# A macaron block on one core: attention's value matmuls in pairs of tiles, first scores regrouped, and some set-up work moved

## The chip, the cores and the metric

The kernel runs on one core of a Trainium2 chip. The metric is the device time of one execution in microseconds (us): the median of 3 runs. Engines are called as in the profile: PE (matrix), PEld (its weight loads), DVE (vector), ACT (scalar), POOL (GpSimd), SP (its queue issues the DMAs).

## The reference

The input x is 8 sequences of 256 tokens with 256 features. Six blocks follow each other, each on the layer-normed x:

```python
x = x + 0.5 * ffn(ln(x))      # ternary weights, 1024 hidden, gelu
x = x + attn(ln(x))           # 16 heads of 16, rotary positions, softmax
x = x + 0.5 * ffn(ln(x))      # the same weights
x = x + 0.5 * gate(ln(x))     # argmax of 626 scores picks a row of a pool, or keeps x
x = x + retention(ln(x))      # 16 heads, decay, causal, group norm, silu gate
x = x + 0.5 * gate(ln(x))
```

Attention computes `softmax(q k^T / 4) v` for each head. Retention computes `(q k^T * decay) v` for t >= s, normalises each head's 16 outputs and multiplies by `silu(x w_g)`.

## The kernel before

Ten stages run in one program (`SCHEDULE`): ffn 0, project 0, attend, output 0, ffn 1, gate 0, project 1, retain, output 1, gate 1. Each goes over 8 batches (`b`, one sequence of 256 tokens, buffers by `p = b % 2`). All weights and x stay in SBUF. Every engine has its own hand-written order of instructions; engines meet at counting semaphores, and an engine takes its instructions in order. `pipeline_by_two(eng, step, lead)` unrolls the first `lead` steps and the last ones and loops over the rest; `unrolled` has no loop.

**Attend.** The 16 heads lie as 8 pairs in two halves of 64 rows (e = 0 low, e = 1 high). For the softmax's maximum the scores are made once with tokens as rows: a "first" is two matmuls (`first_half`, L582 to 591), i = 0 and 1, of 64 rows into PSUM bank e (0 or 1). DVE reduces a first with one instruction (`maxima`, L1446); first f waits for `max_done` of first f - 2, the one before in its bank (L587). A batch has 16 firsts. The maxima are split into three bf16 parts (`max_parts`), turned on PE (`turn_max`, L713) and kept by ACT in `mT`. Then the scores are made a second time, turned: unit u = 2q + j holds quad q of heads and key tile j, four `turned_score` (L721) and four `less_max` (L728) matmuls into banks 2 + 2j and 3 + 2j. ACT takes the exponential of a unit (L1051) into `probs[q % 2]`. `values` (L691) multiplies one key tile of a quad with v: 8 instructions, fp32 in two passes, four column groups; both key tiles add up in bank 6 + q % 2, ACT keeps the sum (`keep_heads`), PE turns it back (`turn_heads`, L667), and DVE divides by the row sums (L1542, L1544). In PE's step each unit interleaves two firsts of a later batch with its own matmuls, and the values of one key tile stand behind it; `turn_heads` stands behind units 3 and 5, `turn_max` behind unit 6. Batch 0 has four extra firsts, one behind each of units 4 to 7; before the loop stand four firsts of batch 1, `hold_clock` (matmuls on ones whose result is not used) and a wait for the last rotation (`multiplied`).

**Retain.** `scores_T` makes for a quad three blocks of 128 x 128 x 4 heads: (0,0), (0,1), (1,1), each with `rs_done`. DVE multiplies the two diagonal ones by the causal mask (L1572), ACT copies the middle one (L1090). `weigh` multiplies with v (L691). PE turns the heads, DVE keeps them (L1578), ACT squares them (L1095), DVE sums (L1583) and ACT takes the root (L1099).

**Seams.** `attention_setup(r)` reduces the largest weight of q and k (L1295), PE spreads it (`spread_max`), and `scale_tables(r)` scales the rotary table (L1310 to L1318). For r = 1 the scaling runs in ffn 1 (PE b = 5, DVE b = 6), the reduction in output 0. `centre_values` takes the mean out of each head of v's weights (L1303 to L1305), on DVE in output 0. DVE's `normalise` of the first two batches of project 1 stands at the end of the gate's steps 6 and 7; PE's `turn_next` waits for it. In the last gate POOL gathers rows for a batch and then adds those of the batch before (L1947). At the start DVE norms two batches, makes the low part of xn (`low`, L1379) and quantises w1 in four parts, and `up` on PE waits for both.

## Time and profile before

| | |
|---|---|
| three runs | 595.67, 596.74, 597.25 us; median 596.74 |
| profiled execution | 596.35 us, of which the span is 594.5 |
| busy in the span | PE 533.1 (90%), PEld 393.1, DVE 456.7 (77%), ACT 354.2 (60%), POOL 236.0 (40%) |
| instructions | 12790 |
| stages on PE, start in us | ffn 0: 15, project 0: 87, attend: 146, output 0: 256, ffn 1: 277, gate 0: 345, project 1: 389, retain: 450, output 1: 520, gate 1: 542 |

The page splits the span by engine, by 40 slices and by line. Timelines list merged runs of instructions with their start and length and, in brackets, the idle time before and the engine that ended it. A matmul's length includes its way through the array, so spacings of starts say more than lengths.

### The profile page before, as it was taken

How to read it: one execution, taken by the hardware profiler on the slowest of the kernel's cores; microseconds unless marked ns; L12 is line 12 of the kernel's file. 1: busy time of each engine (PE TensorE's matmuls, PEld its weight loads, DVE VectorE, ACT ScalarE, POOL GpSimd, SP SyncE). 2: the span in 40 equal slices, each digit the busy share in tenths (PEclk: the TensorE clock that was granted, in tenths of full speed). 3: DMA queues.
4: the chain of work that ended last, by engine and by line, in shares of the span. 5: the costliest groups of instructions: out<-in, count | busy, mean ns of one | idle time of the engine just before them, and what ended most of it. 6: DMA issues, size and time to landing. Idle time of an engine off the chain costs nothing. (4 is left out here: it accounts for less than half of the span.)

```text
span 594.5 us, 12790 instructions
## 1 busy us (share of the span) xinstructions
PE 533.1 (90%) x4584; PEld 393.1 (66%) x4584; DVE 456.7 (77%) x1027; ACT 354.2 (60%) x610; POOL 236.0 (40%) x265
## 2 busy tenths in 40 slices
PE   2699999997999999889899799899999999889992
PEld 1588888775444444477788676578887666677761
DVE  4998887877888886165888869976656889876985
ACT  3757735432777777824877448755446655522883
POOL 2144423464443111002322226743435466661675
PEclk9989999997999999999999999999999999999997
DMA  7700001755510000001000001113556100010233
GB/s 251 260 1 1 0 3 48 186 142 143 154 43 3 1 2 1 2 6 61 1 0 1 2 10 45 53 35 88 145 143 166 29 3 2 1 44 2 63 102 119
DMA packets 41988, 35.12 MB, mean 59 GB/s; under 512 B 3408, under 2 KB 38608, under 8 KB 41936
## 3 DMA queue, kind: packets, MB, share of 16 engines
q1 hardware_dynamic: 40400, 30.22, 18.2%
q0 software_dynamic: 1536, 4.20, 2.4%
q8 instruction: 33, 0.54, 0.4%
q14 instruction: 19, 0.16, 0.1%
HBM read 15.53 MB, written 2.10 MB: 30 GB/s over the span
## 5 line engine op out<-in xcount | busy, mean ns | idle before, releaser
L1446 DVE TENSOR_REDUCE mx<-ps 128x2 f32<-128x512 f32 x128 | 82.0, 684 | 11.3 <-PE ps L588 10.0
L1051 ACT ACTIVATE work<-ps,small 128x1024 f32<-128x1024 f32 x64 | 71.0, 1116 | 27.3 <-PE ps L728 26.5
L691 PE MATMUL ps<-work,vaug 128*32 128x256 f32 (+1 forms) x1024 | 68.1, 361 | 6.8 <-DVE vouts L1544 5.5
L562 PE MATMUL ps<-late,stacks 128*128 128x256 f16 x512 | 63.4, 280 | 10.5 <-DVE stacks L1388 10.5
L1759 POOL TENSOR_TENSOR rstd<-ve,powers 128x2 f32<-128x2 f32 x24 | 17.2, 716 | 125.7 <-DVE ve L1340 125.7
L542 PE MATMUL ps<-late 128*128 128x256 f16 x512 | 60.7, 278 | 4.9 <-issue 2.7
L946 ACT ACTIVATE stacks<-ps,b1s 128x256 f32<-128x256 f32 x128 | 51.3, 469 | 20.1 <-PE ps L542 17.0
L562 PEld LDWEIGHTS ps<-late,stacks 128*128 128x128 f16 x512 | 51.1, 100 | 18.2 <-DVE stacks L1388 6.7
L611 PE MATMUL ps<-turned_x,wqk 128*128 128x256 f32 x256 | 60.6, 382 | 0.7 <-ACT turned_x L928 0.7
L542 PEld LDWEIGHTS ps<-late 128*128 128x128 f16 x512 | 50.0, 100 | 14.7 <-issue 6.9
L1388 DVE SCALAR_TENSOR_TENSOR stacks<-stacks,small 128x1024 f16<-128x1024 f32 x32 | 48.9, 1527 | 14.1 <-ACT stacks L954 13.6
L611 PEld LDWEIGHTS ps<-turned_x,wqk 128*128 128x128 f32 x256 | 47.0, 190 | 7.7 <-issue 1.2
L721 PE MATMUL ps<-stacks 64*128 64x256 f16 x256 | 47.8, 278 | 0.0
L588 PE MATMUL ps<-stacks 64*128 64x256 f16 x256 | 43.2, 280 | 5.1 <-DVE mx L1446 5.1
L1572 DVE TENSOR_TENSOR work<-ps,mT 128x512 f32<-128x512 f32 x64 | 41.7, 678 | 7.8 <-PE ps L810 7.5
L1827 POOL TENSOR_TENSOR ropes<-turn,ropes 128x1024 f16<-128x1024 f32 x16 | 34.2, 2138 | 33.2 <-ACT ropes L988 33.2
L728 PE MATMUL ps<-mT,late 64*128 64x256 bf16 x256 | 47.1, 275 | 0.0
L1939 POOL DMA_INDIRECT work<-in_rows,safe x32 | 31.6, 989 | 34.9 <-issue 21.7
L1759 POOL TENSOR_TENSOR kept_rstd<-ve,powers 128x2 f32<-128x2 f32 x24 | 19.2, 800 | 63.6 <-DVE ve L1340 63.6
L691 PEld LDWEIGHTS ps<-work,vaug 128*32 128x32 f32 x1024 | 24.1, 108 | 30.6 <-issue 15.3
L1488 DVE TENSOR_TENSOR turn<-ps,table 128x1024 f32<-128x1024 f32 x16 | 19.6, 1224 | 28.2 <-PE ps L611 28.2
L889 PE MATMUL ps<-late,turned_x 128*128 128x313 f32 x128 | 38.5, 428 | 0.8 <-issue 0.8
(156 smaller groups left out, 1167.0 us busy)
## 6 DMA issues: line engine op xcount, KB each, us to landing
stacks<-ropes SPq DMA_DIRECT2D x128, 128.0 KB, 2.7
table<-in_c_tables SPq DMA_DIRECT2D x4, 512.0 KB, 7.9
out_x<-x SPq DMA_DIRECT2D x7, 256.0 KB, 2.1
x<-in_L_attn_x SPq DMA_DIRECT2D x1, 1536.0 KB, 13.4
wqkv<-in_L_attn_w_qkv SPq DMA_DIRECT2D x2, 768.0 KB, 6.6
stacks<-in_w1T SPq DMA_DIRECT2D x2, 512.0 KB, 6.6
stacks<-in_w2T SPq DMA_DIRECT2D x1, 1024.0 KB, 10.0
vouts<-in_gatewT SPq DMA_DIRECT2D x1, 626.0 KB, 4.0
```

Source lines behind the costliest of these rows:

```text
L542: m = nc.tensor.matmul(bank(1 + q, 2, T)[:, f2, :], w1q[:, k, ft * P:(ft + 1) * P], xx[:, p, k, :], start=(i == 0), stop=(i == 2 * KT - 1))
L562: m = nc.tensor.matmul(bank(5 + p, TT, D)[:, j, :], hx[:, p, ft, j * P:(j + 1) * P], w2q[:, ft, :], start=(ft == 0 and hx is hh), stop=(ft ...
L588: m = nc.tensor.matmul(bank(base + e, 2, T)[:, i, :], stack[rows, b, pair, 0, j * P:(j + 1) * P], stack[rows, b, pair, 1, :], start=True, ...
L611: m = nc.tensor.matmul(bank(1 + 2 * p + which, KT, T)[:, c, :], wqk[:, k, which, c, :], xT[:, p, k, :], start=(k == 0), stop=(k == KT - 1))
L691: m = nc.tensor.matmul(to[32 * g:32 * g + 32, cols], vaug[:, p, j, h, :], rhs, start=(j == 0), stop=(j == TT - 1), tile_position=(0, 32 * g))
L721: nc.tensor.matmul(bank(2 + 2 * j + e, 2, T)[:, s, :], stack[rows, b, 2 * q + s, 1, j * P:(j + 1) * P], stack[rows, b, 2 * q + s, 0, :], s ...
L728: return nc.tensor.matmul(bank(2 + 2 * j + e, 2, T)[:, s, :], minus[rows, 8 * e + 2 * q + s, :], mT[rows, p, :], start=False, stop=True)
L946: m = nc.scalar.activation(hf[:, p, ft, :], bank(1 + q, 2, T)[:, f2, :], ACT.Gelu, bias=b1s[:, ft:ft + 1], scale=1.0 / XN_SCALE)
L1051: nc.scalar.activation(probs[:, q % 2, j], ps[:, 2 + 2 * j:4 + 2 * j, :].rearrange("p a (b n) -> p (a b) n", b=2), ACT.Exp, scale=sc(S_SCA ...
L1388: V.scalar_tensor_tensor(out=hl[:, p, fs, :], in0=hf[:, p, fs, :], scalar=sc(H_SCALE), in1=hh[:, p, fs, :], op0=ALU.mult, op1=ALU.subtract ...
L1446: V.tensor_reduce(mx[:, p, j, 8 * e + pair:8 * e + pair + 2], bank(base + e, 2, T), AX.X, ALU.max).then_inc(max_done, 1)
L1572: V.tensor_tensor(probs[:, q % 2, j, :, 0:P], bank(3 * (q % 2) + 2 * j, 4, P), causal.unsqueeze(1).to_broadcast([P, 4, P]), ALU.mult).then ...
```

## The change

Attend: odd units become plain (`plain_unit`: eight matmuls, no firsts), the values of both key tiles of a quad follow them, then `turn_heads` where there is one, and then two firsts (`two_firsts`). Even units stay. In batch 0 unit 0 has no firsts inside and each even unit has two extra firsts behind it (`FIRSTS_IN_FIRST`); before the loop two firsts stand in place of four, and the clock-holding matmuls are regrouped (4, then `turn_max`, then 10). Retain: the third block is now the middle one, one DVE instruction masks both diagonal blocks, and ACT copies and squares the turned heads from PSUM. Seams: the second `scale_tables` goes to output 0 (PE and DVE step 2, bank 5), `centre_values` to POOL ahead of output 0, `normalise` of project 1's first batches to the front of the gate's steps, the last gate's add of batch 5 ahead of the gathers of batch 6, the first `low` behind the first quantised part, and w1 is loaded and summed in halves of k instead of columns. The feed-forward loop on PE unrolls two steps instead of one. Cut to its core:

```diff
 PART_SLOTS = ((1, 1), (0, 2), (1, 2), (0, 3))
...
             for half in range(2):
-                sp.dma_start(w1raw[:, :, w1_half(half)], w1_d[:, :, w1_half(half)]).then_inc(in_w1[half], 16)
...
                     if following(b) and not (isinstance(b, int) and b == 0):
...
+                pipeline_by_two(pe, step, lead=2)
...
                 stack_landed(pe, 0, 1)
-                for f in range(4):
-                    if f == 2:
-                        hold_clock(5, 6)
-                        turn_max(0, 0)
+                for f in range(2):
                     for i in range(2):
                         first_half(1, f, i, 0)
-                hold_clock(5, 6)
+                hold_clock(4, 6)
+                turn_max(0, 0)
+                hold_clock(10, 6)
                 pe.wait_ge(multiplied, 3 * NB)
...
-                    begun = 4 if b == 0 else FIRSTS_AHEAD
+                    begun = 2 if b == 0 else FIRSTS_AHEAD
...
+                    def first_unit():
+
+                        pe.wait_ge(mT_ready, 1)
+                        for g in (2, 0, 1, 3):
+                            turned_score(0, 0, 0, g)
+                            m = less_max(0, 0, 0, g)
+                        m.then_inc(st_done, 1)
+
+                    def plain_unit(q):
+
+                        wait(pe, exp_done, b * 8 + 2 * q)
+                        for s in range(2):
+                            for e in (1, 0):
+                                turned_score(b, q, 1, 2 * e + s)
+                            for e in (1, 0):
+                                m = less_max(p, q, 1, 2 * e + s)
+                        m.then_inc(st_done, 1)
+
+                    def two_firsts():
+
+                        low_first, high_first = first(), first()
+                        for i in range(2):
+                            low_first(i)
+                            high_first(i)
+
                     def unit(u):
                         q, j = u // 2, u % 2
+                        if b == 0 and u == 0:
+                            return first_unit()
+                        if j == 1:
+                            return plain_unit(q)
                         low_first, high_first = first(), first()
...
                             unit(u)
-                            if b == 0 and u >= 8 + 4 - FIRSTS_AHEAD:
+                            for _ in range(FIRSTS_IN_FIRST[u] if b == 0 and u % 2 == 0 else 0):
                                 extra = first()
                                 for i in range(2):
                                     extra(i)
-                            if u >= 2:
-                                values(b, p, (u - 2) // 2, 0, (u % 2,))
+                            if u >= 2 and u % 2 == 1:
+                                values(b, p, u // 2 - 1, 0)
                         if preceding(b):
-                            if u < 2:
-                                values(b - 1, 1 - p, 3, 0, (u,))
+                            if u == 1:
+                                values(b - 1, 1 - p, 3, 0)
                             elif u in (3, 5):
                                 turn_heads(b - 1, 1 - p, 0, (u - 3) // 2)
+                        if u % 2 == 1 and present(b):
+                            two_firsts()
                         if u == 1 and not present(b):
                             turn_out(0, 0, 0)
...
-                    for i, (kj, tj) in enumerate(((0, 0), (0, 1), (1, 1))):
+                    for i, (kj, tj) in enumerate(((0, 0), (1, 1), (0, 1))):
...
-                            wait(pe, masked, b * 8 + (2 * q - 2))
+                            wait(pe, masked, b * 4 + (q - 1))
...
-                    pe.wait_ge(masked, b * 8 + (2 * q + 2))
+                    pe.wait_ge(masked, b * 4 + (q + 1))
...
+                        weigh(b, p, 1)
                     if preceding(b):
                         turn_heads(b - 1, 1 - p, 1, 1)
                     if present(b):
-                        weigh(b, p, 1)
                         scores_T(b, p, 3)
...
+                    if r == 0 and b == 2:
+                        spread_max(1)
...
-                    act.wait_ge(rs_done, b * 12 + (3 * q + 2))
+                    act.wait_ge(rs_done, b * 12 + (3 * q + 3))
                     act.wait_ge(pv_done, b * QUADS + (NB * QUADS + q - 1))
-                    nc.scalar.activation(probs[:, q % 2, 0, :, P:T], bank(3 * (q % 2) + 1, 4, P), ACT.Copy).then_inc(copied, 1)
-
-                def square(b, p, j):
-
-                    act.wait_ge(heads_kept, b * 2 + (j + 1) + START)
-                    nc.scalar.activation(ysq[:, j], yc[:, p, j], ACT.Square).then_inc(squared, 1)
+                    nc.scalar.activation(probs[:, q % 2, 0, :, P:T], bank(3 * (q % 2) + 2, 4, P), ACT.Copy).then_inc(copied, 1)
+
+                def keep_turned_heads(b, p, j):
+
+                    act.wait_ge(o_turned, b * 2 + (2 * NB + j + 1) + START)
+                    if j == 0:
+                        wait(act, gated, b - 1)
+                    turned_heads = bank(7, H, 32)[:, :, 0:HD]
+                    nc.scalar.activation(yc[:, p, j], turned_heads, ACT.Copy)
+                    nc.scalar.activation(ysq[:, j], turned_heads, ACT.Square).then_inc(heads_kept, 1)
 
...
+                    if preceding(b):
+                        keep_turned_heads(b - 1, 1 - p, 0)
+                    if present(b):
                         keep_heads(b, p, 0, 1)
-                    if present(b):
                         past(b, 2)
+                        keep_heads(b, p, 1, 1)
                     if preceding(b):
-                        square(b - 1, 1 - p, 0)
-                    if present(b):
-                        keep_heads(b, p, 1, 1)
+                        keep_turned_heads(b - 1, 1 - p, 1)
+                    if present(b):
                         past(b, 3)
-                    if not present(b):
+                        keep_heads(b, p, 2, 1)
+                    else:
                         first_keep_out(1)
-                    if preceding(b):
-                        square(b - 1, 1 - p, 1)
-                    if present(b):
-                        keep_heads(b, p, 2, 1)
...
             for half in range(2):
-                absolute_sum(w1raw[:, :, w1_half(half)], over1[:, :, w1_half(half)], in_w1[half], (8, 10)[half])
...
-                gelu_scales()
                 for b in range(2):
                     normalise(0, b, b)
-                low(0, 0)
+                gelu_scales()
                 dve.wait_ge(totalled, 1)
                 threshold(bank(7)[:, 0:1])
                 for q in range(FT // 2):
                     quantize_w1(q)
+                    if q == 0:
+                        low(0, 0)
...
+                link(V.tensor_reduce(sc(23), bank(7 - 2 * r)[:, 0:P], AX.X, ALU.max))
...
                         add(b - 1, 1 - p)
...
-                    if isinstance(b, int) and b == (NB - 1, NB - 2)[r]:
-                        scale_tables(r)
+                    if r == 0 and isinstance(b, int) and b == NB - 1:
+                        scale_tables(0)
...
-                maxima(1, 1, 0, 4)
+                maxima(1, 1, 0, 2)
...
-                        maxima(b + 1, 1 - p, 4 if isinstance(b, int) and b == 0 else FIRSTS_AHEAD, 16)
+                        maxima(b + 1, 1 - p, 2 if isinstance(b, int) and b == 0 else FIRSTS_AHEAD, 16)
...
+                def mask(b, q):
+
+                    dve.wait_ge(rs_done, b * 12 + (3 * q + 2))
+                    dve.wait_ge(pv_done, b * QUADS + (NB * QUADS + q - 1))
+                    units = ps[:, 3 * (q % 2):3 * (q % 2) + TT, :].rearrange("p j (g n) -> p j g n", g=4)
+                    V.tensor_tensor(probs[:, q % 2, :, :, 0:P], units,
+                                    causal.unsqueeze(1).unsqueeze(1).to_broadcast([P, TT, 4, P]), ALU.mult).then_inc(masked, 1)
...
                 def variance(b):
                     for j in range(TT):
-                        dve.wait_ge(squared, b * 2 + (j + 1))
+                        dve.wait_ge(heads_kept, b * 2 + (j + 1) + START)
...
-                        if present(b):
-                            mask(b, i // 2, i % 2)
                         if two_back:
                             refine(b - 2, p, i)
+                        if present(b) and i < 2:
+                            mask(b, i)
                     if two_back:
                         refine(b - 2, p, 4)
-                    if preceding(b) and present(b - 1):
-                        keep_heads(b - 1, 1 - p, 0)
-                    if present(b):
-                        mask(b, 2, 0)
-                        mask(b, 2, 1)
-                    if preceding(b) and present(b - 1):
-                        keep_heads(b - 1, 1 - p, 1)
-                    if present(b):
-                        mask(b, 3, 0)
-                        mask(b, 3, 1)
+                    if present(b):
+                        mask(b, 2)
+                        mask(b, 3)
                     if preceding(b) and present(b - 1):
                         variance(b - 1)
...
-                        centre_values()
+                        scale_tables(1)
...
+                        for _, next_l in next_norm("gate", r) if b in (NB - 2, NB - 1) else ():
+                            dve.wait_ge(xn_ready, next_l * NB)
+                            dve.wait_ge(turned, next_l * NB + b + 1 - NB)
+                            normalise(next_l, b + 2 - NB, p)
...
-                        for _, next_l in next_norm("gate", r) if b in (NB - 2, NB - 1) else ():
-                            dve.wait_ge(turned, next_l * NB)
-                            normalise(next_l, b + 2 - NB, p)
...
+                wv = wqkv[:, :, 2 * D:].rearrange("p k (h d) -> p k h d", h=H)
+                ws, wm = (t[:].rearrange("p (k h) -> p k h", k=KT) for t in (wsum, wmean))
+                pool.wait_ge(in_att1, 16 * 3)
+                G.tensor_copy(ws, wv[:, :, :, 0]).then_inc(centre_step, 1)
+                for d in range(1, HD):
+                    pool.wait_ge(centre_step, d)
+                    G.tensor_tensor(ws, ws, wv[:, :, :, d], ALU.add).then_inc(centre_step, 1)
+                pool.wait_ge(centre_step, HD)
+                G.tensor_scalar(wm, ws, -1.0 / HD, 0.0, ALU.mult, ALU.add).then_inc(centre_step, 1)
+                pool.wait_ge(centre_step, HD + 1)
+                G.tensor_tensor(wv, wv, wm.unsqueeze(3).to_broadcast([P, KT, H, HD]), ALU.add).then_inc(values_centred, 1)
...
+                    early = last_of_all(b + 1, r)
+                    if early:
+                        add(b - 1, 1 - p)
                     if present(b):
                         gather(b, p)
-                    if preceding(b) and not last_of_gate(b - 1):
...
+                    if r == 0:
+                        centre_values()
```

## Rows read from the trace of the kernel before

**Rows 1.** Busy time by stretch; columns in its first line; attention's start, a steady batch, retention.

```profile
core 0: us, PE busy (x) PEld busy (x) DVE busy (x) ACT busy (x) POOL busy (x), PEclk, DMA share, GB/s
449.00:519.00 70.00, 64.64 (x999) 46.26 (x998) 61.62 (x140) 41.40 (x89) 39.12 (x34) 1.00 0.14 34
144.00:160.40 16.40, 15.16 (x163) 8.08 (x161) 12.46 (x21) 10.58 (x12) 6.54 (x9) 0.84 0.39 91
200.90:214.50 13.60, 12.79 (x174) 6.34 (x170) 11.46 (x21) 10.37 (x14) 1.97 (x6) 1.00 0.01 1
```

**Rows 2.** Waits of PE: us in total, times, longest.

```profile
PE ps L562 <- DVE stacks L1388: 10.5, 4, 4.8
...
PE ps L691 <- DVE vouts L1544: 5.5, 14, 0.5
...
PE ps L667 <- ACT turned_x L1038: 3.3, 5, 1.0
```

**Rows 3.** PE in order of time: start, us, what; a steady batch.

```profile
199.59 0.28 PE L588 MATMUL ps<-stacks 64*128 64x256 f16 x1
...
199.71 0.27 PE L588 MATMUL ps<-stacks 64*128 64x256 f16 x1
...
201.36 0.28 PE L588 MATMUL ps<-stacks 64*128 64x256 f16 x1
...
201.90 0.64 PE L691 MATMUL ps<-work,vaug 128*32 128x256 f32 x8
202.47 0.28 PE L588 MATMUL ps<-stacks 64*128 64x256 f16 x1
```

**Rows 4.** DVE in order of time, the same batch.

```profile
200.01 2.62 DVE L1446 TENSOR_REDUCE mx<-ps 128x2 f32<-128x512 f32 x4 [0.28 <-PE ps L588]
```

**Rows 5.** The page's groups: busy, mean ns | idle before; first-score maxima.

```profile
L1446 DVE TENSOR_REDUCE mx<-ps 128x2 f32<-128x512 f32 x128 | 82.0, 684 | 11.3 <-PE ps L588 10.0
```

**Rows 6.** PE in order of time, the end of attention.

```profile
251.40 1.07 PE L691 MATMUL ps<-work,vaug 128*32 128x256 f32 x16
```

**Rows 7.** Order of time, PE and DVE: attention's start and batch 1.

```profile
137.23 1.38 PE L496 MATMUL ps<-ones 128*128 128x128 f32 x10
...
140.18 1.27 DVE L1491 TENSOR_TENSOR turn<-ps,table 128x512 f32<-128x512 f32 x2
...
143.23 2.50 PE L496 MATMUL ps<-ones 128*128 128x128 f32 x10
...
160.43 0.28 PE L588 MATMUL ps<-stacks 64*128 64x256 f16 x1
```

**Rows 8.** Order of time, all engines: the end of the second feed-forward net.

```profile
326.60 1.91 PE L562 MATMUL ps<-late,stacks 128*128 128x256 f16 x16
...
330.33 0.28 DVE L1310 TENSOR_REDUCE small<-ps 128x1 f32<-128x128 f32 x1
...
334.10 1.15 ACT L954 ACTIVATE stacks<-stacks,small 128x1024 f16<-128x1024 f32 x1
...
339.09 2.42 PE L562 MATMUL ps<-late,stacks 128*128 128x256 f16 x16 [3.36 <-DVE stacks L1388]
...
342.15 2.69 PE L562 MATMUL ps<-late,stacks 128*128 128x256 f16 x16
```

**Rows 9.** Order of time: the first output projection.

```profile
265.53 0.66 PE L703 MATMUL ps<-ident,turned_x 128*128 128x128 f32 x4
...
267.47 0.81 POOL L1759 TENSOR_TENSOR rstd<-ve,powers 128x2 f32<-128x2 f32 x1 [31.23 <-DVE ve L1340]
```

**Rows 10.** Order of time: from the first gate to the second projection.

```profile
378.72 0.72 POOL L1759 TENSOR_TENSOR rstd<-ve,powers 128x2 f32<-128x2 f32 x1
...
386.31 0.66 PE L490 MATMUL ps<-ident,turned_x 128*128 128x128 f32 x4 [2.35 <-DVE turned_x L1348]
```

**Rows 11.** Order of time: the last add of POOL.

```profile
589.76 1.27 POOL L1947 TENSOR_TENSOR x<-x,work 128x512 f32<-128x512 f32 x1
```

**Rows 12.** Order of time: the start.

```profile
12.45 0.69 DVE L1379 SCALAR_TENSOR_TENSOR late<-ps,late 128x512 f16<-128x512 f32 x1 [1.43 <-ACT late L932]
```

39 lines of the change are left out of this document (13 added, 26 removed).

## The prediction

> **What bounds the kernel now.** I read the busy time by stretch first, then PE, DVE and ACT in order of time inside each stretch that the diff touches, then the waits of PE. Attention is the longest stage. A batch of it takes some 13.6 us, with PE busy 12.79 and DVE 11.46 of them, ACT 10.37 [rows 1]: PE bounds it, with DVE close behind. The clock is at its upper level (1.00) there, and 0.84 in the first stretch, after a pause of PE. PE's waits on others are few: the groups to see are the weighted sums of the feed-forward net behind DVE L1388, the values behind L1544, and the head transposes of retention behind ACT L1038 [rows 2]; a single long one is the transpose of [rows 10]. So a microsecond taken from PE, or from a wait of PE, is a microsecond of the whole, and so is one added.
>
> **Attention, the loop over units.** Now each of 8 units of a batch issues eight turned scores and max terms with four first-score matmuls between them, and behind it eight value matmuls. First scores go to two PSUM banks, 0 and 1, low and high by turns; `first_half` (L587) lets one start only when DVE has reduced the one before it in the same bank (L1446). After the change even units are as before, odd ones have no firsts, then come 16 value matmuls, then four first-score matmuls (a low and a high first), and *at once* the next even unit with its own low and high first. Four firsts come together, for two banks.
>
> The pieces, from a steady batch [rows 3]. An even unit runs from 199.59, its second low half starts at 199.71. In the odd unit behind it the high first waits until 201.36, values start at 201.90, the next unit at 202.47 (eight values cost 0.57). A pair of units takes 202.47 - 199.59 = 2.88. From the start of the high first to the values it is 0.54: four more pairs of matmuls on the two halves of the array at some 0.108, 0.43, and 0.11 for the change to another kind. DVE starts 200.01 - 199.71 = 0.30 behind the second half of a first, and four maxima take 2.62, one 0.68 [rows 5], so they start (2.62 - 0.68) / 3 = 0.65 apart [rows 4]; the wait of 201.36 ends 0.03 behind the second maximum's end, 200.01 + 0.65 + 0.68 = 201.34. 16 values on end take 1.07 busy where 8 take 0.64 and 0.57 to the next instruction, so 1.00 against 2 x 0.57 [rows 3, 6].
>
> The new pair of units, with the four extra matmuls at 0: their second halves start at 0.11, both maxima follow, from 0.41 to 1.09 and 1.06 to 1.74. The even unit would start at 0.22 but its low first waits until 1.12, its high first until 1.77 (+0.03). From the high first to the end of the even unit 0.43, the odd unit 0.43, the change 0.11, values 1.00: 1.77 + 1.97 = 3.74. Against 2.88 that is **+0.86 a pair**. The two maxima of the even unit end by 3.1, so DVE then waits; a division (L1542 and L1544, some 0.8 with its gap) fits from 1.74 to 2.5, ahead of the values at 2.74, and so the wait of the values for it goes: 5.5 / 14 = 0.39 [rows 2], twice a batch, less where values follow. A batch: 4 x 0.86 - 0.72 + about 0.1 for the extra change at `turn_max` = +2.8. Batches 1 to 5: **+14.1**. ACT has 10.37 a batch [rows 1] and is never last.
>
> Batch 6 has firsts in its first half only: two stalls, +1.7, and the values of unit 5 then wait for a division queued behind the last maximum, about +1.3; against it the pairs without firsts save (2 x (0.54 + 0.57) = 2.22 against 0.43 + 0.54 + 1.00 = 1.97), and the wait for L1544 goes. I take +0.7; batch 7 is bound by ACT already, -0.2. Together **+0.5** (0 to 1.5).
>
> **Attention, its start.** Before, the last multiplication ends at 140.18 + 1.27 = 141.45, but PE has two more firsts and then ten clock-holding instructions of 0.25 each (143.23 to 145.7) to do; PE had been idle and the ten take 2.50 where ten earlier ones take 1.38 [rows 7]. After it, 20 such instructions follow `turn_max` at 139.2, and at 0.125 each they end at 141.9, so the first unit starts at about 142.2 in place of 145.67 and at the upper clock. But 22 firsts now fall into batch 0 in place of 20, in bursts of six between value groups: pairs then cost, by the same steps, 1.77 + 0.43, 1.1 more for the two extra firsts (each behind the maximum before it), 0.43 + 0.11 + 1.00 = about 4.8, for three pairs, from a start at 144.7 (the maxima of four firsts behind the first unit). Batch 1 then starts at 144.7 + 14.5 + 0.3 for `turn_max` + 1.12 = 160.6 against 160.43 [rows 7]. **+0.2** (-2 to +2). Attention in all: +14.8.
>
> **The second layer's table scaling, moved out of the feed-forward net.** `scale_tables(1)` is on DVE from 330.33 to 333.08; behind it stand the norm and L1388 of the last batch. PE waits 3.36 until 339.09 and then runs at its lower level: 2.42 and 2.69 where 16 take 1.91 at the upper one [rows 8]. Without it ACT's last high half (334.10 + 1.15 = 335.25) is last, DVE's L1388 ends at 336.6, PE starts there: -2.4, with a pause of 0.9 in which I expect no fall of the clock: (342.15 + 2.69) - 339.09 = 5.75 against 1.91 + 0.6 + 1.91 = 4.4, -1.4. **-3.8** (-2 to -4.2). It comes back in the output projection: in step 2, DVE has now the centring until 265.06, PE's next transpose waits for the copy behind it and starts at 265.53 [rows 9]; the scaling takes 2.75 from 263.5, so that copy starts at 266.3. **+1.2** (0.8 to 1.6); PE is continuous behind it, so nothing takes it back. PE's `spread_max` stands where PE waits for DVE anyway. The centring becomes 18 POOL instructions at the end of attention; POOL waits 31.23 there, until 267.47 [rows 9], so 0, and at some 0.3 to 0.5 each 6 to 9 us if that cover were gone.
>
> **First norm of the next projection.** Its `normalise` stands at 385.53 behind all of the maxima and indices of a batch, and PE's transpose waits 2.35 for it. Its root is there at 378.72 + 0.72 [rows 10], so in front of L1669 it runs at 381.5 and PE goes on. DVE's maxima of that batch come 0.8 later, where ACT waits for a gather anyway. **-2.2** (-1 to -2.5). **Last adds:** POOL adds batch 5 before the gathers of batch 6 and so before those of batch 7, not between them; the gathers of batch 6 come 0.9 later but the last add 0.6 earlier. **-0.6** (-1.3 to +0.5) [rows 11].
>
> **Retention.** Two masks become one instruction of twice the size, and the kept heads go to ACT. DVE gains, but PE is the bound: busy 64.64 of 70 us [rows 1]. Its waits (3.3 for ACT L1038 [rows 2]) come from ACT's root behind DVE's variance; the mask starts 0.25 later and ends 0.2 later. **-0.7** (-2.5 to +1.5).
>
> **Start.** The first `low` moves behind the first quantisation. Before, it ran in a wait for the total (12.45 to 13.14, total at 13.0); after, it adds its 0.68 ahead of PE's first matmul and ahead of DVE's chain [rows 12]. The weight halves are read in rows of 4 KB in place of 2 KB; with a gain of 0 to 0.8 in landing I take 0.25. **+0.4** (-0.3 to +0.7). The Trainium skill's "DMA: Bandwidth & Descriptors", in its table of figures at the top, has rows of 512 B and more at full rate; by it the longer rows bring nothing and the term would be +0.65. No row of before can tell.
>
> **Sum:** 14.8 - 3.8 + 1.2 - 2.2 - 0.6 - 0.7 + 0.4 = +9.1. The profiled execution took 596.35, the span 594.5 of it; the median of the three runs, 596.74, is 0.07% off. 596.74 + 9.1 = **605.8**.
>
> **Rivals.** (a) *The clock falls in attention*, 5 in 100. PE then pauses 0.9 and 0.3 to 0.5 in every pair. For it: the stretch at 0.84 after a pause; against it: pauses of this size in the steady batches left it at 1.00. At the lower level the 1.97 of matmuls of a pair takes up to twice as long; with half of 23 pairs so, 606 + 23 = 629. The Trainium skill's "TensorE: Matmul & The Clock Gate", section "A second HAM failure mode", says that short pauses between matmul groups can make the clock swing; that is this rival. (b) *The seams bring little*, 13 in 100: another engine is late in each of the places where a wait goes. The ACT and POOL starts [rows 8 to 10] speak against it. Half of -7.3 gone: 609.5. (c) *DVE hides the bursts*, 6 in 100, the other side: if the wait of the firsts were under 0.47 a pair, the saving of PE would show, as 2 x 0.57 - 1.00 in the values and three changes of kind at 0.11. Attention would fall to DVE's bound, 12.3 a batch, -6 and with the seams -12: 585. Against it: the two maxima alone are 1.33 long and nothing of PE but the firsts stands before them. (d) *It cancels*: batch 0 gains 2 from the earlier start and warm clock, retention 2.5, pairs lose only 0.5: 597, 6 in 100. Forecast: 70 in 100, own range 602 to 609.
>
> **How the numbers follow.** About 0.3% (1.8 us) is what can be told from no change. Faster: (c) and a little of (d), 0.07. Same: 0.05. Slower: 0.88. The range reaches into (b): 600 to 611.
>
> **What would show it.** In attention of the changed kernel: low and high firsts of even units waiting for L1446 at the start of every second unit, DVE idle twice a pair, a batch of 16.4 us with PE busy still some 12.5; the wait before the last L562 down from 3.36 to under 1; the L490 wait of 2.35 gone. A batch of attention under 14 us would refute the main step; a clock under 1.00 from batch 1 on would make it (a).

## The result and the profile after

The changed kernel takes **610.53 us** (median of 4, 610.19 to 610.83), the kernel before 596.20 in the same call (594.95 to 597.25): 1.024 of it, 95% interval 1.0226 to 1.0253. It is slower by 14.3 us. The profiled execution of after took 610.44 us, its span is 608.4.

The waits of PE in the changed kernel (us in total, times, longest; answers [rows 2]):

```profile
PE ps L586 <- DVE mx L1471: 22.0, 31, 0.9
PE ps L560 <- DVE stacks L1413: 5.2, 4, 1.6
PE ps L665 <- ACT turned_x L1068: 4.6, 5, 1.2
...
PE ps L689 <- DVE vouts L1569: 1.3, 1, 1.3
```

L586 is the first-score matmul (L588 before), L1471 DVE's maximum. The wait that tops the list stood at 5.1 us before; the weighted sums' wait for L1413 went from 10.5 to 5.2 and the values' wait for DVE's division from 5.5 to 1.3, as the change means it; the head transposes' wait for ACT rose from 3.3 to 4.6.

One pair of units of a steady batch, PE and DVE in order of time (answers [rows 3, 4]):

```profile
193.84 2.48 DVE L1471 TENSOR_REDUCE mx<-ps 128x2 f32<-128x512 f32 x4 [0.86 <-PE ps L586]
194.59 0.28 PE L586 MATMUL ps<-stacks 64*128 64x256 f16 x1 [0.78 <-DVE mx L1471]
...
195.19 0.28 PE L586 MATMUL ps<-stacks 64*128 64x256 f16 x1
...
196.16 1.07 PE L689 MATMUL ps<-work,vaug 128*32 128x256 f32 x16
197.16 0.39 PE L586 MATMUL ps<-stacks 64*128 64x256 f16 x4
...
197.59 1.89 DVE L1471 TENSOR_REDUCE mx<-ps 128x2 f32<-128x512 f32 x3 [1.27 <-PE ps L586]
198.34 0.28 PE L586 MATMUL ps<-stacks 64*128 64x256 f16 x1 [0.78 <-DVE mx L1471]
```

The even unit starts at 194.59 and again at 198.34: 3.75 a pair, where the forecast has 3.74 and before had 2.88. The two firsts behind the values (four matmuls) start at 197.16, the low first of the next unit waits until 198.34 and the high one another 0.6 (195.19 - 194.59), and DVE stands idle for 1.27 ahead of 197.59. Such a gap comes once a pair (0.86 to 1.85, 5.1 us in the batch), where the forecast had named two. The transposes of the maxima, one place in every batch, give the batch (first and last start; three batches' transposes, so two batches between them): (208.2 - 175.2) / 2 = 16.5 us, forecast 16.4.

```profile
L711 PE MATMUL ps<-identb,mparts x6: 219/224/230, 175.2 to 208.2; 128*128 128x128 bf16 x6
```

Busy time by stretch, as [rows 1] (retention, attention's start, one batch):

```profile
core 0: us, PE busy (x) PEld busy (x) DVE busy (x) ACT busy (x) POOL busy (x), PEclk, DMA share, GB/s
460.10:530.10 70.00, 64.00 (x991) 45.93 (x990) 54.64 (x86) 45.62 (x101) 38.55 (x34) 1.00 0.15 37
142.50:161.60 19.10, 14.78 (x161) 6.62 (x160) 14.11 (x24) 11.20 (x13) 8.77 (x10) 0.91 0.68 196
194.59:211.08 16.49, 12.95 (x170) 6.63 (x171) 11.11 (x21) 9.84 (x13) 1.97 (x6) 1.00 0.00 1
```

A batch holds the same work (PE 12.95 against 12.79, DVE 11.11 against 11.46) in 2.9 us more: both engines wait for each other by turns. The granted clock stays at its upper level, 1.00, with pauses of 0.8 in it: rival (a) is out. The forecast had set against it that pauses of this size left the clock at 1.00 in the steady batches of before, but the longest there were 0.5; it is this trace that shows it. The page named beside the rival, the Trainium skill's "TensorE: Matmul & The Clock Gate", section "A second HAM failure mode", speaks of short pauses that make the clock swing; the trace does not show that here.

The seams (order of time: the last weighted sums of the second feed-forward net; the output projection's third transpose; the two transposes between the first gate and the second projection, with the norm):

```profile
353.41 1.91 PE L560 MATMUL ps<-late,stacks 128*128 128x256 f16 x16 [1.21 <-DVE stacks L1413]
...
282.15 0.66 PE L701 MATMUL ps<-ident,turned_x 128*128 128x128 f32 x4 [1.21 <-DVE turned_x L1551]
...
391.22 0.60 PE L488 MATMUL ps<-ident,turned_x 128*128 128x128 f32 x4
...
396.40 0.60 PE L488 MATMUL ps<-ident,turned_x 128*128 128x128 f32 x4
```

The 3.36 of [rows 8] is 1.21, more than the 0.9 that was forecast, and the 16 behind it run in 1.91, so the clock did not fall; the scaling has come back as 1.21 in the output projection; the 2.35 of [rows 10] is gone.

Where the time went, by stretches between marks of PE (first matmul of the first projection, last turned score, first and last matmul of the second projection, end), each difference of two start times of the line view (attention's part holds the first projection too). Each row is one execution; "old" is as before the change, the loop is attention's:

| profiled execution | to proj. 1 | attention's part | to proj. 2 | proj. 2 | retention to end | span |
|---|---|---|---|---|---|---|
| before | 86.7 | 164.4 | 138.1 | 58.3 | 147.0 | 594.5 |
| after | 87.6 | 178.4 | 133.5 | 59.1 | 149.8 | 608.4 |
| old loop | 88.1 | 163.6 | 132.9 | 58.6 | 149.3 | 592.5 |
| old loop, old retention | 86.7 | 163.7 | 132.9 | 58.6 | 146.8 | 588.7 |
| mixed loop, old retention | 87.7 | 158.1 | 133.4 | 59.2 | 147.0 | 585.4 |

Attention's part is +14.0, the stretch with table scaling and norm -4.6, retention and what follows +2.8.

### The profile page after: what moved, and what is told of

The parts are those of the page before. It is cut to its first block and busy times, and to the rows that moved or that the text cites. A ratio compares the mean times of both kernels' runs of the same rounds, so it can differ in the third digit from the quotient of the medians.

```text
span 608.4 us, 12826 instructions
## 1 busy us (share of the span) xinstructions
PE 532.1 (87%) x4616; PEld 397.2 (65%) x4616; DVE 447.4 (74%) x976; ACT 356.3 (59%) x626; POOL 239.6 (39%) x283
## 5 line engine op out<-in xcount | busy, mean ns | idle before, releaser
L1471 DVE TENSOR_REDUCE mx<-ps 128x2 f32<-128x512 f32 x128 | 80.5, 682 | 35.6 <-PE ps L586 35.5
L1081 ACT ACTIVATE work<-ps,small 128x1024 f32<-128x1024 f32 x64 | 69.0, 1114 | 45.4 <-PE ps L726 45.3
L560 PE MATMUL ps<-late,stacks 128*128 128x256 f16 x512 | 61.0, 273 | 5.2 <-DVE stacks L1413 5.2
L689 PE MATMUL ps<-work,vaug 128*32 128x256 f32 (+1 forms) x1024 | 62.3, 361 | 2.8 <-DVE vouts L1569 1.3
L1413 DVE SCALAR_TENSOR_TENSOR stacks<-stacks,small 128x1024 f16<-128x1024 f32 x32 | 48.8, 1526 | 16.7 <-ACT stacks L984 16.6
L586 PE MATMUL ps<-stacks 64*128 64x256 f16 x256 | 37.3, 276 | 24.1 <-DVE mx L1471 22.0
L560 PEld LDWEIGHTS ps<-late,stacks 128*128 128x128 f16 x512 | 49.8, 98 | 11.8 <-issue 6.2
L1597 DVE TENSOR_TENSOR work<-ps,mT 128x1024 f32<-128x1024 f32 x32 | 38.7, 1213 | 12.9 <-PE ps L838 12.9
L586 PEld LDWEIGHTS ps<-stacks 64*128 64x128 f16 x256 | 10.8, 94 | 51.3 <-DVE mx L1471 37.9
L689 PEld LDWEIGHTS ps<-work,vaug 128*32 128x32 f32 x1024 | 27.8, 110 | 24.7 <-issue 9.6
L719 PE MATMUL ps<-stacks 64*128 64x256 f16 x256 | 41.2, 274 | 0.3 <-ACT work L1081 0.2
L726 PE MATMUL ps<-mT,late 64*128 64x256 bf16 x256 | 41.3, 273 | 0.0
```

The source lines that it names most:

```text
L560: m = nc.tensor.matmul(bank(5 + p, TT, D)[:, j, :], hx[:, p, ft, j * P:(j + 1) * P], w2q[:, ft, :], start=(ft == 0 and hx is hh), stop=(ft ...
L586: m = nc.tensor.matmul(bank(base + e, 2, T)[:, i, :], stack[rows, b, pair, 0, j * P:(j + 1) * P], stack[rows, b, pair, 1, :], start=True, ...
L689: m = nc.tensor.matmul(to[32 * g:32 * g + 32, cols], vaug[:, p, j, h, :], rhs, start=(j == 0), stop=(j == TT - 1), tile_position=(0, 32 * g))
L719: nc.tensor.matmul(bank(2 + 2 * j + e, 2, T)[:, s, :], stack[rows, b, 2 * q + s, 1, j * P:(j + 1) * P], stack[rows, b, 2 * q + s, 0, :], s ...
L726: return nc.tensor.matmul(bank(2 + 2 * j + e, 2, T)[:, s, :], minus[rows, 8 * e + 2 * q + s, :], mT[rows, p, :], start=False, stop=True)
L1081: nc.scalar.activation(probs[:, q % 2, j], ps[:, 2 + 2 * j:4 + 2 * j, :].rearrange("p a (b n) -> p (a b) n", b=2), ACT.Exp, scale=sc(S_SCA ...
```

## The experiments

Twelve kernels, each timed in 4 to 7 runs beside 11 or 12 of the kernel before (medians 596.45, 596.07 and 596.90 in the three calls). "Old" is as before the change.

| kernel | us | ratio to before, 95% |
|---|---|---|
| after, old attention loop | 593.42 | 0.9948 (0.9934 to 0.9962) |
| the same, old retention | 590.47 | 0.9897 (0.9882 to 0.9913) |
| after, firsts ahead of values | 593.31 | 0.9951 (0.9934 to 0.9969) |
| after, one first ahead | 600.16 | 1.0057 (1.0041 to 1.0072) |
| old loop, values paired | 601.08 | 1.0077 (1.0063 to 1.0091) |
| old loop and retention, masks in one | 593.09 | 0.9948 (0.9932 to 0.9963) |
| ..., heads on ACT | 591.37 | 0.9913 (0.9895 to 0.9930) |
| ..., old start | 590.79 | 0.9907 (0.9891 to 0.9923) |
| ..., old table scaling | 593.38 | 0.9956 (0.9942 to 0.9971) |
| ..., old norm | 592.60 | 0.9929 (0.9914 to 0.9944) |
| ..., late add | 590.37 | 0.9902 (0.9885 to 0.9918) |
| mixed loop, old retention | 586.83 | 0.9835 (0.9820 to 0.9849) |

**The attention loop alone.** `attend` of PE and DVE put back, all else as changed.

```diff
-                        if j == 1:
-                            return plain_unit(q)
...
-                        if u % 2 == 1 and present(b):
-                            two_firsts()
+                            if u >= 2:
+                                values(b, p, (u - 2) // 2, 0, (u % 2,))
```

> The changed kernel with the attention loop of before (PE and DVE, prologue too); all the seams, the start and retention stay as changed. Theory: the loop alone costs the change its time, as the stage marks of the two traces say (+14.6 us of attention), and all the rest together is worth -0.4: 610.5 - 14.6 = 595.9 us, no difference from before that can be told. Rival 1: the seams as I had predicted them, -5.7: 590.5. Rival 2: part of attention's loss is hidden or given back by later stages, so less comes back: 598 to 600.

593.42: 17.1 us come back, more than the 14.6 of my theory, and the rest of the change is worth 3.0, between my theory (0.4) and rival 1 (5.7). The marks show 14.8 of the 17.1 in attention's part, 0.5 in the second projection and 0.5 at the end; some 1 more is the distance of this profiled execution (594.32) from its median. Parts that cancel (0.5 less up to the first projection, 0.6 more up to the second) make up the rest. So the loop is the loss, more than all of it.

**Retention undone as well.**

> As the run with the attention loop of before, and retention of before as well (masks one by one, heads kept by DVE, squares by ACT, old order on PE). Theory: the new retention costs time, because ACT's copies of the heads and DVE's double mask lengthen the way from variance to root, on which PE's sums wait (waits of PE for ACT 4.6 in place of 3.3 in the trace, +2.2 us between the marks): 2 us less than the run with new retention, about 593.8 us. Rival: the +2.2 us arose in the output stage or by the later first copy, not in the loop: within 0.5 us of the other run.

590.47, 2.95 us less: the new retention costs. The last column of the table has 149.3 against 146.8.

**The order of firsts and values.** Nothing but the place and order of the four first-score matmuls of a pair of firsts changes. The 16 values on end and the plain odd units stay:

```diff
-                        for i in range(2):
-                            low_first(i)
-                            high_first(i)
+                        for each in (low_first, high_first):
+                            for i in range(2):
+                                each(i)
...
+                            if u % 2 == 1:
+                                two_firsts()
                             if u >= 2 and u % 2 == 1:
                                 values(b, p, u // 2 - 1, 0)
...
-                        if u % 2 == 1 and present(b):
-                            two_firsts()
```

> The changed kernel with the pair of first scores behind an odd unit put in front of its 16 value matmuls, each first whole (low, then high). Nothing is added or left out. Theory: the loss is DVE's two maxima standing bare between four firsts in a row; with values (1.0 us) between the two pairs of firsts the maxima run beside them. By the steps of the forecast: even unit's maxima 0.41 to 1.74, the pair waits until 1.12 and 1.77, its second half at 1.99, change 0.11, values 1.00: a pair of units 3.1 in place of 3.75, about -0.6 x 23 = -14: 597 us (595 to 601). Rival: the loss comes from the 16 values on end, or from units of different kinds, whatever the order of firsts: 609 to 611.

593.31, as fast as with the old loop, and 17.2 under the changed kernel: the order carries the whole loss, and neither the 16 values on end nor the plain units do. (The place of the pair and the order inside it change together; what each is worth alone was not tried.) The profiled execution is the longest of the six, 597.28, but its excess lies outside attention: attention's part takes 162.7 in it, 163.6 with the old loop. PE and DVE there, a pair with head transposes behind it:

```profile
196.40 0.39 PE L586 MATMUL ps<-stacks 64*128 64x256 f16 x2 [0.32 <-DVE mx L1471]
196.99 0.39 PE L586 MATMUL ps<-stacks 64*128 64x256 f16 x2 [0.21 <-DVE mx L1471]
197.31 1.07 PE L689 MATMUL ps<-work,vaug 128*32 128x256 f32 x16
```

```profile
195.66 2.48 DVE L1471 TENSOR_REDUCE mx<-ps 128x2 f32<-128x512 f32 x4
```

DVE runs four maxima on end, beside the odd unit and the values. PE's waits for the maxima are 6.1 us in all from 160 to 251 us of the trace, where the changed kernel has 17.7. It beat my 597, yet not by its steady batches: they take (199.7 - 171.0) / 2 = 14.35, 0.8 more than with the old loop. What makes it up stands at both ends: the transpose of batch 1's maxima starts 68.5 us behind the projection's first matmul (70.8 with the old loop), and from that of batch 7 to the last turned score it is 10.3 (11.6). That led to the last run.

**Half the dose.** The low first ahead of the values, the high one behind.

```diff
-                            two_firsts()
+                            one_first()
...
+                            if u % 2 == 1:
+                                one_first()
```

> The changed kernel with only the low one of the pair of first scores ahead of an odd unit's values, the high one behind them: half the dose between the changed kernel (610.5 us, a batch of 16.5) and the run with both ahead (593.3, a batch of 14.3). Theory: what costs is how many maxima stand bare between the firsts of neighbouring groups. The high first (second half at 0.11 behind the values) leaves one maximum, 0.41 to 1.09, before the even unit's high first, which without it would stand at 0.49: a wait of 0.63, then 0.43 and 0.43 for the units, 0.22 for the low first, 0.22 for two changes of kind, 1.00 for the values: 3.4 a pair of units against 3.2 and 3.75: 598 us (596 to 600). Rival: each first behind the values costs alike, half of the 17: 602.

600.16, just outside the theory's 596 to 600 and under the rival's 602. The view of the transposes for none and for half of the pair behind the values (that for all of it stands above):

```profile
L711 PE MATMUL ps<-identb,mparts x6: 219/224/229, 171.0 to 199.7; 128*128 128x128 bf16 x6
```

```profile
L711 PE MATMUL ps<-identb,mparts x6: 219/224/230, 186.5 to 217.3; 128*128 128x128 bf16 x6
```

Batches of 14.35, 15.4 and 16.5. In the steady batches the steps are nearly even (1.05 and 1.1). In the times they are not, 6.9 and 10.4 us, for the way from the transposes of batch 0's maxima to those of batch 1's takes 16.0, 16.1 and 18.6 us: the burst of extra firsts costs there only when both stand behind the values. So this run does not decide between the finer model of single maxima and "each first behind the values costs alike"; both say that the distance between firsts is what counts.

**Values paired, firsts everywhere.** Only the pairing, on the old loop:

```diff
-                            if u >= 2:
-                                values(b, p, (u - 2) // 2, 0, (u % 2,))
+                            if u >= 2 and u % 2 == 1:
+                                values(b, p, u // 2 - 1, 0)
```

> The run with the attention loop of before, and only the value matmuls of both key tiles together behind odd units; every unit keeps its two firsts among its turned scores. Theory: the value matmuls of the even unit were what stood between two pairs of firsts; without them the odd unit's low and high first wait until 1.12 and 1.77 behind the even one's maxima, then 0.54 to the values, 0.11 and 1.00: 3.3 a pair in place of 2.88, +0.4 x 23 = +9 to the run with the old loop, about 605 us. Rival: the pairing by itself gains what it takes out (0.14 a pair and a change of kind), -3 us, and only the firsts behind the values cost: 593 us.

601.08, 7.7 over the old loop (theory 9, rival -3). Its waits of PE for the maxima:

```profile
PE ps L586 <- DVE mx L1441: 15.7, 30, 2.6
```

With the old loop these waits are 0.4 us from 160 to 251 us of the trace, here 10.4. The pairing by itself is a loss, though it takes two changes of kind out of each pair of units and the values' wait for the division away: the values of the even unit were the spacer between two pairs of firsts. The changed kernel does this and also moves the odd unit's pair behind the values, straight ahead of the next unit's pair, so that nothing at all stands between these two.

**Retention, one part at a time.** First the two masks made one instruction, with the order of scores:

```diff
-                        if present(b):
-                            mask(b, i // 2, i % 2)
                         if two_back:
                             refine(b - 2, p, i)
+                        if present(b) and i < 2:
+                            mask(b, i)
```

> The run with retention of before, with the two masks of a quad made one instruction and the order of the scores that goes with it; heads stay on DVE. Undoing all of the new retention gave 2.95 us. Theory: the one mask can start only when two score groups are there and PE's weighted sums wait for its whole length of 1.21 us in place of two of 0.68 with the first begun earlier, which shortens DVE's idle time but not the path: most of the 2.95 is here, 592.5 us (591.5 to 593). Rival: all of it comes from the heads on ACT: 590.5 or below, since DVE is 3 us less busy.

Then the copy of the turned heads moved from DVE to ACT:

```diff
-                    V.tensor_copy(yc[:, p, j], bank(7, H, 32)[:, :, 0:HD]).then_inc(heads_kept, 1)
+                    nc.scalar.activation(yc[:, p, j], turned_heads, ACT.Copy)
+                    nc.scalar.activation(ysq[:, j], turned_heads, ACT.Square).then_inc(heads_kept, 1)
```

> The run with retention of before, with the turned heads copied by ACT in place of DVE (and its order of work); masks stay one by one. Theory of the one mask: little here, 590.5 to 591.5 us. Rival: ACT's copies (0.38 us) and squares stand in front of its copies of the weighted sums, on which PE waits, so the 2.95 us are here: 593 us or more.

593.09 and 591.37: the masks cost 2.6, the heads 0.9. Each ratio has some 0.9 us to either side, a difference of two some 1.3, so the heads are not told from nothing, and I did not follow them. The order of the score blocks goes with the masks, and was not priced apart. The trace shows no wait of PE for a mask, so what I had expected (its weighted sums waiting for the longer one) is not the reason. A better one shows in the order of time of DVE, ACT and POOL. With single masks (L1577 is the variance's scaling, L1099 ACT's root, L1585 the reciprocal, L1564 a mask, L1917 to L1923 POOL's four steps on the values):

```profile
476.08 1.27 POOL L1923 TENSOR_TENSOR vouts<-table,late 128x512 f32 x1 [0.26 <-POOL table L1921]
...
476.81 0.59 DVE L1577 TENSOR_SCALAR table<-table 128x32 f32<-128x32 f32 x1
477.43 0.23 ACT L1099 ACTIVATE table<-table 128x32 f32<-128x32 f32 x1 [0.95 <-DVE table L1577]
477.44 0.69 DVE L1564 TENSOR_TENSOR work<-ps,mT 128x512 f32<-128x512 f32 x1
...
478.05 0.34 DVE L1585 RECIPROCAL table<-table 128x32 f32<-128x32 f32 x1
...
480.73 1.06 POOL L1917 TENSOR_TENSOR table<-table 128x512 f32<-128x512 f32 x1 [2.20 <-DVE table L1599]
```

With the masks in one (POOL's last step is L1921 there, its first L1915):

```profile
478.29 0.74 DVE L1575 TENSOR_REDUCE table<-table 128x16 f32<-128x256 f32 x2
...
478.60 1.27 POOL L1921 TENSOR_TENSOR vouts<-table,late 128x512 f32 x1 [0.26 <-POOL table L1919]
...
479.06 0.85 DVE L1577 TENSOR_SCALAR table<-table 128x32 f32<-128x32 f32 x1
...
479.95 0.23 ACT L1099 ACTIVATE table<-table 128x32 f32<-128x32 f32 x1 [1.32 <-DVE table L1577]
...
480.21 0.35 DVE L1585 RECIPROCAL table<-table 128x32 f32<-128x32 f32 x1 [0.30 <-ACT table L1099]
480.48 1.18 DVE L1564 TENSOR_TENSOR work<-ps,mT 128x1024 f32<-128x1024 f32 x1
...
483.51 1.06 POOL L1915 TENSOR_TENSOR table<-table 128x512 f32<-128x512 f32 x1 [2.99 <-DVE table L1599]
```

Read it as a ring that goes round once a batch: L1577 ends, ACT takes the root, DVE refines it between the masks, POOL runs its four steps, and L1577 of the next batch ends just behind the last of them (477.40 against POOL's 477.35; 479.91 against 479.87). From L1577's end to POOL's first step it is 480.73 - 477.40 = 3.33 with single masks and 483.51 - 479.91 = 3.60 with the joined one: the mask that used to fill the wait for the root stands behind the reciprocal, DVE idles 0.30. In the other turns of the steady batches it is 3.19 or 3.20 and 3.58 to 3.61, 0.4 more. PE's head transposes wait for ACT, which has the root in its queue: 4.2 in place of 3.1 us; the rest of PE's loss lies in shorter gaps. From one clock-holding group to the fourth next (each opens a batch's weighted sums) it is 504.78 - 470.83 = 33.95 and 508.39 - 472.93 = 35.46, so 0.38 a batch, and with seven turns some 2.6. This is read from the two traces; no run changes the order around the root alone.

**The seams, one at a time,** each undone in the kernel with old loop and old retention (590.47). The start, then the table scaling, the norm, the last add:

```diff
-                    quantize_w1(q)
-                    if q == 0:
-                        low(0, 0)
+                low(0, 0)
```

> The run with attention loop and retention of before, and the start of before as well (W1 fetched in column halves, the first low half ahead of the quantisation). Theory: the new start is worth nothing by the marks (first projection matmul at 86.7 us in both profiles of 594.5 and 588.7), since what comes earlier waits 3.0 us for DVE's low half of the second batch: 590 to 591.2 us. Rival: my forecast's +0.4 for the new start was right or too low: 589.5 to 590.1. Other rival: landing earlier is a real gain that the clock's fall behind the 3.0 us pause hides in some runs only: 591.5 or more.

```diff
+                    if isinstance(b, int) and b == (NB - 1, NB - 2)[r]:
+                        scale_tables(r)
```

> The run with attention loop and retention of before, and the second layer's table scaling back in the second feed-forward net (PE's maximum spread too; the centring stays on POOL). Theory: the marks of the two profiles give -4.0 us between output projection and gate and +1.2 us in the output projection for the move, so undoing it costs 2.8: 593.3 us. Rival: the gain there came from the other loop bounds of PE or from the norm, and the scaling is covered: 590 to 591.

```diff
-                            dve.wait_ge(xn_ready, next_l * NB)
-                            normalise(next_l, b + 2 - NB, p)
                         best(b, 0)
```

> The run with attention loop and retention of before (590.5 us), and the first norm of the second projection back behind the maxima and indices of the gate. Theory: as forecast the move takes away PE's wait of 2.35 us and nothing takes it back (marks from the gate's first matmul to the projection's: 44.5 before, 42.1 with the move), so this is 592.8 us. Rival: DVE's later maxima and gather give part of it back in the stage behind: 591.5.

```diff
-                    if early:
-                        add(b - 1, 1 - p)
```

> The run with attention loop and retention of before (590.5 us), and POOL's add of batch 5 back between the gathers of batch 7 in the last gate. Forecast: the early add is worth 0.6, so 591.1 us. Theory now, from the marks (gate to end of span 52.2 with it, 52.3 before): nothing, 590.5, since the add behind ACT holds up the gathers of batch 6 by what it saves later.

Undone, the start costs 0.3, the scaling 2.9, the norm 2.1, the add -0.1 (by the ratios 0.6, 3.5, 1.9 and 0.3, each with some 1.3 us to either side, so start and add are not told from nothing). Scaling and norm keep what they promise and nothing downstream takes it back.

The 2.9 of the scaling has two parts. In the profiled execution with the old scaling, the fastest of its seven (592.48), PE's pause is that of [rows 8] to 0.01, yet the 16 matmuls behind it run in 1.91 and not in 2.42:

```profile
339.27 1.91 PE L560 MATMUL ps<-late,stacks 128*128 128x256 f16 x16 [3.37 <-DVE stacks L1378]
```

From the second net's first matmul to the gate it is 68.0 in the kernel before, 66.4 here and 64.0 with the scaling moved. So 2.4 of the 4.0 us are the wait, and 1.6 are the clock, which falls behind the same pause in one execution and not in the other. This run also puts back PE's single unrolled step in the feed-forward loop; what that is worth alone was not tried.

The start is a case of its own. In the changed kernel:

```profile
11.51 0.16 DVE L1269 TENSOR_SCALAR small<-ps 128x1 f32<-128x1 f32 x1 [0.21 <-PE ps L506]
...
13.27 0.68 DVE L1404 SCALAR_TENSOR_TENSOR late<-ps,late 128x512 f16<-128x512 f32 x1
...
14.94 1.28 PE L540 MATMUL ps<-late 128*128 128x256 f16 x5
```

The total is there at 11.5 and not at 13.0, for W1 lands sooner (a half 5.6 us from its issue, 6.6 before). But the moved `low` ends at 13.95, and PE's four transposes behind it (1.09 us) come ahead of its first matmul, which starts at 14.94 where it was 14.95. Later PE waits 2.4 or 3.0 us for DVE's low half. This pause is not the new start's: with the old start back it is 2.4 too, and the two kernels without it (the one before and that with the old scaling) are those whose feed-forward loop on PE unrolls one step; they wait 4.8 and 4.4 us for DVE's low part of the gelu's output (L1388 before the change) some 5 us earlier instead. With two steps unrolled the first batch's second layer begins behind 24 clock-holding matmuls, which those two kernels lack in the trace. What comes after the pause differs from one execution to the next: the old loop's kernel, and the same with old retention,

```profile
34.85 5.33 PE L540 MATMUL ps<-late 128*128 128x256 f16 x32 [3.01 <-DVE late L1374]
```

```profile
35.08 3.67 PE L540 MATMUL ps<-late 128*128 128x256 f16 x32 [3.01 <-DVE late L1371]
```

The granted clock of 35 to 40 us is 0.66 in the one and 1.00 in the other. That is the 1.4 us between 88.1 and 86.7 in the table of marks; it may be behind a good part of the spread of these kernels' runs, which is not shown.

**Put together.** Batches 0, 7 and the end of 6 in the new form with the firsts ahead of the values, the others with the old loop:

```diff
+                    def paired(u):
+
+                        return b in (0, NB - 1, NB) or (b == NB - 2 and u >= 4)
...
-                        if j == 1:
+                        if j == 1 and paired(u):
                             return plain_unit(q)
```

> Put together from the runs: all seams, retention of before, attention's early first unit and, for batches 0, 7 and the second half of 6, paired values with the firsts ahead of them; batches 1 to 5 and the first half of 6 with the loop of before (13.55 us a batch against 14.3). Theory: turn_max of batch 1 comes 2.3 us earlier after the projection's start than with the old prologue (68.5 against 70.8), and the last batch's takes 10.3 in place of 11.6 to the last turned score: 590.5 - 3.6 = 586.9 us, faster than both kernels. Rival: what comes early runs into DVE's division or ACT's exponentials at the joint of the two forms: 589 to 590.5.

586.83, 10.1 us under the kernel before and 3.6 under the best so far, as worked out from the marks. Its steady batch is that of before, (197.3 - 183.7) = 13.6; attention's part is 158.1 in the table against 163.7.

## Why the forecast came out as it did

I had forecast 605.8 with 600 to 611, and slower with 0.88; it is 610.5, slower, 0.5 inside the range's upper end and above the likeliest case's own 602 to 609. The change is +14.3 us where +9.1 was forecast, so direction and main mechanism are right, and that the range still holds the time owes something to its reach. Term by term, forecast first, then by runs:

- **Attention** +14.8; 17.1 by the run with the old loop, 14.0 to 14.8 by the marks. The mechanism and its size in the steady batches are right: 3.75 for 3.74 a pair, 16.5 for 16.4 a batch, both firsts of the even unit waiting, PE's first unit at 142.6 for 142.2. Of the 2.3 us between the run and the marks 0.5 lies in the second projection, where PE waits 1.4 for ACT L1040 and 0.9 with the old loop, 0.5 at the end, and 0.9 is the distance of the old loop's profiled execution from its median. Why the loop should cost time behind attention stays open.
- **Table scaling** -3.8 and +1.2: net -2.6, by the run -2.9. The wait in the output projection is 1.21. **Norm** -2.2, by the run -2.1. **Centring on POOL** nothing: it ends at 261.48 in the changed kernel's trace, and POOL then waits 22.66, until 284.14.
- **Last adds** -0.6; nothing. What failed is "the gathers of batch 6 come 0.9 later but the last add 0.6 earlier": the gather of batch 6 is at 597.37, 0.9 later against the stage's start as forecast, but the add stands itself 1.52 behind ACT, and a DVE step of 0.17 that batch 6's shift needs takes 1.27 beside it. The last add starts 0.3 earlier against its stage, not 0.6, and the stage ends no sooner.

```profile
595.95 1.26 POOL L1976 TENSOR_TENSOR x<-x,work 128x512 f32<-128x512 f32 x1 [1.52 <-ACT work L1189]
595.97 1.27 DVE L1714 TENSOR_SCALAR kept_scale<-kept_by 128x2 f32<-128x2 f32 x1
...
597.37 0.96 POOL L1968 DMA_INDIRECT work<-in_rows,safe  x1
```

- **Retention** -0.7 (-2.5 to +1.5); +2.95. This is the step that failed, in sign and beyond its bound, and it is most of the miss (3.65 of 5.2). I had seen that PE's waits come from ACT's root behind DVE's variance, and then counted DVE's busy time as a gain and the mask's end (0.2 later) as all of the harm. But in a ring what counts is the order inside it: a long mask in place of two short ones, behind the reciprocal instead of before it, goes with 0.38 more on each turn. The bound should have been taken from the order of time around L1585, not from shares of busy time.
- **Start** +0.4; -0.3 or nothing. I took 0.25 for the landing of W1; it was some 1 us, and the total came 1.5 sooner, and none of it reached the end, for DVE's `low` and PE's transposes were next in line. The rule that I had set beside it, the Trainium skill's "DMA: Bandwidth & Descriptors", table of figures at the top (rows of 512 B and more at full rate), would have the longer rows bring nothing; the halves land in 5.4 us with 4 KB rows and in 6.1 with 2 KB in two kernels that differ in the start alone, and over all traces in 5.2 to 5.9 (twelve) against 6.1 and 6.6 (two), so for this transfer the measurement decides against it.

The sum of what the runs give comes close: 17.1 + 2.95 - 2.9 - 2.1 - 0.3 + 0.1 = 14.9 against 14.3 measured. Of the rivals, (b) did not happen: the seams and the start together bring 6.0 us. (c) did not either: DVE hides most of the wait only with the firsts ahead of the values (6.1 us of waits in place of 17.7), and even there a batch takes 14.35 and not 12.3. In (d) a pair would have lost 0.5; it lost 0.87.

## What to carry to other kernels

Where a producer fills two buffers and the consumer's time for one is longer than the producer's, what counts is the spacing of the fills: work of another kind between them is cover, and gathering it into one block, with the fills in another, uncovers it, even though both engines' busy time hardly changes. Before gathering, put the fills in front of the block. And where an engine's wait goes round a ring of several engines, join or move nothing in that ring by its busy time; follow one turn of it in order of time.

## What I had not expected of the hardware

Some small DVE instructions on SBUF do not end while an instruction of POOL runs. The variance's scaling (L1577, a tensor_scalar of 128x32) takes 0.18 us alone and up to 1.01 beside POOL, and ends 0.04 behind POOL's end in all twelve turns of the two kernels above in which it starts inside a POOL step; the 0.17 us step at 595.97, a tensor_scalar as well, took 1.27 and ended with POOL's add. The Trainium skill's "SBUF — State Buffer", section "SBUF: two separate sides", says that DVE in some forms and POOL hold a shared pair of ports for a whole instruction, and that the other blocks: the trace agrees, with these numbers. It does not hold for every small step on SBUF: the two sums of the variance (L1575, tensor_reduce), the second of which starts inside the POOL step at 478.60, end at 479.03, 0.84 ahead of POOL, and one takes 0.41 us alone and beside POOL. The masks, which read PSUM, keep their 1.2 us.
